# Two-layer graph network on one core: who issues the five loads of weights

## The edit

The five loads are issued by ScalarE, on its own DMA queue, at these places of its ramp: K and Q ahead of everything, V after the high part of graph 1's h1, O after the first half of Q's high part, W1 ahead of the normalisation of graph 4. The waits of the fourth and the fifth load go with them. SP's ramp keeps the order of all that is left.

```diff
--- before.py
+++ after.py
@@ -310,12 +310,6 @@
         @block.sync
         def _(sp):
             n = Counts(sp)
-            def load_w(j):
-                if j >= 3:
-                    sp.wait_ge(w_lo_part, W_PARTS * (j - 2))
-                w = (WkT, WqT, WvT, WoT, W1)[j]
-                sp.dma_start(w_raw[:, j % 3].rearrange("p c e -> p (c e)"), w).then_inc(w_in[j], 16)
-
             def load_bias_columns():
                 sp.dma_start(b_col[:], bias_columns.rearrange("p (b c) -> p b c", b=3)).then_inc(bias_columns_in, 16)
 
@@ -406,15 +400,12 @@
 
             def ramp():
                 load_x_norm(0)
-                load_w(0)
                 load_bias_columns()
                 load_x_res(0)
                 load_x_norm(1)
-                load_w(1)
                 h1_split(0)
                 turn_h1(0)
                 load_x_norm(2)
-                load_w(2)
                 load_adj(0)
                 load_x_norm(3)
                 load_x_res(1)
@@ -425,7 +416,6 @@
                 load_x_norm(4)
                 load_x_res(2)
                 load_adj(2)
-                load_w(3)
                 x_norm_used(1)
                 load_x_norm(5)
                 h1_split(2)
@@ -434,7 +424,6 @@
                 load_x_norm(6)
                 h1_split(3)
                 turn_h1(3)
-                load_w(4)
                 load_bo()
                 h1_split(4)
                 h1T_used(4)
@@ -977,6 +966,12 @@
         def _(act):
             n = Counts(act)
 
+            def load_w(j):
+                if j >= 3:
+                    act.wait_ge(w_lo_part, W_PARTS * (j - 2))
+                w = (WkT, WqT, WvT, WoT, W1)[j]
+                nc.scalar.dma_start(w_raw[:, j % 3].rearrange("p c e -> p (c e)"), w).then_inc(w_in[j], 16)
+
             def high_parts(j, i):
                 act.wait_ge(scales_made, j + 1)
                 cols = slice(i * W_COLS, (i + 1) * W_COLS)
@@ -1102,13 +1097,17 @@
                     nc.scalar.activation(h2_parts[:, u % 2, 0], h2[:], ACT.Copy).then_inc(h2_hi_made, 1)
 
             def ramp():
+                load_w(0)
+                load_w(1)
                 norm_1(0)
                 norm_1_high(0)
                 norm_1(1)
                 norm_1_high(1)
+                load_w(2)
                 high_parts(0, 0)
                 high_parts(0, 1)
                 high_parts(1, 0)
+                load_w(3)
                 norm_1(2)
                 norm_1_high(2)
                 high_parts(1, 1)
@@ -1117,6 +1116,7 @@
                 norm_1(3)
                 norm_1_high(3)
                 evacuate_qk(-1, 2, qk_b_psum, qk_b_lo_made, qk_b_made)
+                load_w(4)
                 norm_1(4)
                 norm_1_high(4)
                 evacuate_qk(-1, 0, qk_a_psum, qk_a_lo_made, qk_a_made)
```

## The program it belongs to

```python
# layer 0: attention over the adjacency
h = jnp.maximum(_layernorm(x, axis=-1), 0.0)
q, k, v = (proj(Wq, bq), proj(Wk, bk), proj(Wv, bv))
scores = jnp.einsum('bhqd,bhkd->bhqk', q, k) * SCALE
scores = scores * (adj + adj)[:, None, :, :]
ctx = jnp.einsum('bhqk,bhkd->bhqd', softmax(scores), v)
x = x + jnp.einsum('bse,fe->bsf', ctx, Wo) + bo
# layer 1: graph attention
h = jnp.maximum(_layernorm(x, axis=-1), 0.0)
Wh = jnp.einsum('bsi,io->bso', h, W)
e = leaky_relu(Wh @ a[:512] + jnp.swapaxes(Wh @ a[512:], 1, 2), 0.2)
attention = jax.nn.softmax(jnp.where(adj > 0.5, e, NEG_INF), axis=1)
x = x + elu(jnp.einsum('bst,bto->bso', attention, Wh))
```

## Where the time went without the edit

| what | value |
|---|---|
| device time, median of 3 runs | 2030.08 us (2029.48 to 2031.93) |
| the profiled execution, its own time | 2030.2 us |
| its span in the trace | 2028.4 us |
| mean granted clock of TensorE | 0.998 of 2.4 GHz |
| VectorE busy | 1760.8 us (87%) |
| ScalarE busy | 1595.0 us (79%) |
| GpSimd busy | 1402.9 us (69%) |
| DMA moved | 258.30 MB, mean 127 GB/s |

### One profiled run, no edit

The page is one execution under the profiler, slowest core; times in us unless marked ns, Lnnn a source line. Parts: engine busy times, 40 slices in busy tenths (PEclk is TensorE's granted clock), DMA queues, the critical chain, the costliest instruction groups (busy, mean ns, idle before and its releaser), DMA issues.

```text
span 2028.4 us, 54468 instructions
## 1 busy us (share of the span) xinstructions
PE 2000.2 (99%) x17508; PEld 1281.8 (63%) x17508; DVE 1760.8 (87%) x4152; ACT 1595.0 (79%) x4491; POOL 1402.9 (69%) x1416
## 2 busy tenths in 40 slices
PE   7999999999999999999999999999999999999997
PEld 6666666666666666666666666666666666666653
DVE  8988888888888888888888888888888888888886
ACT  5778877877787787778778787877888787787885
POOL 3767776776777677677767767776776777677683
PEclk9999999999999999999999999999999999999999
DMA  6555555555555555555555545555555555555553
GB/s 199 132 125 129 132 122 131 123 134 125 126 130 123 130 122 136 123 128 129 125 129 123 135 122 130 126 128 127 124 134 124 130 125 128 127 124 129 118 105 84
DMA packets 611642, 258.30 MB, mean 127 GB/s; under 512 B 545040, under 2 KB 561424, under 8 KB 610960
## 3 DMA queue, kind: packets, MB, share of 16 engines
q1 hardware_dynamic: 611600, 257.78, 53.8%
HBM read 89.92 MB, written 33.55 MB: 61 GB/s over the span
## 4 chain that ended last, share of the span: by engine, by line
PE 97%; DVE 1%; DMA 1%; issue 0%; ACT 0%; POOLq 0%; POOL 0%; SPq 0%; ACTq 0%; DVEq 0%
PE ps_qk_b L739 6%; PE ps_qk_a L739 6%; PE ps_qk_a L742 6%; PE ps_qk_a L740 6%; PE ps_whh L739 5%; PE ps_qk_b L740 5%; PE ps_qk_b L742 5%; PE ps_v_edge L739 5%; PE ps_v_edge L742 5%; PE ps_v_edge L740 5%; PE ps_whh L740 5%; PE ps_whh L742 5%; PE ps_o L740 5%; PE ps_o L739 5%; PE ps_o L742 5%; PE ps_scores L781 5%
## 5 line engine op out<-in xcount | busy, mean ns | idle before, releaser
L1046 ACT ACTIVATE probs<-probs,neg_max 128x128 f32<-128x128 f32 x1024 | 396.2, 406 | 3.2 <-DVE neg_max L1408 3.2
L594 POOL TENSOR_TENSOR w_raw<-probs,w_raw 128x512 f16<-128x512 f32 x128 | 170.9, 1335 | 201.8 <-ACT w_raw L1073 201.8
L594 POOL TENSOR_TENSOR p_parts<-probs,p_parts 128x512 f16<-128x512 f32 x128 | 170.4, 1331 | 201.4 <-ACT p_parts L1073 201.3
L550 POOL TENSOR_TENSOR qk_lo<-qk,qk_hi 128x512 f16<-128x512 f32 x256 | 297.5, 1163 | 11.7 <-DVE qk_hi L1358 11.7
L579 POOL TENSOR_TENSOR probs<-probs,row_inv_scaled 128x512 f32<-128x512 f32 x256 | 262.5, 1047 | 5.9 <-DVE row_inv_scaled L1466 5.8
L1504 DVE SCALAR_TENSOR_TENSOR x<-ps_o,undo,x_res 128x512 f32<-128x512 f32 x128 | 96.1, 751 | 146.5 <-PE ps_o L742 145.5
L1046 ACT ACTIVATION_READ_ACCUMULATOR probs<-probs,neg_max 128x1 f32 x1024 | 211.4, 206 | 0.0
L1348 DVE TENSOR_TENSOR h_parts<-h,h_parts 128x512 f16<-128x512 f32 x256 | 209.9, 820 | 1.1 <-ACT h_parts L1102 1.0
L1004 ACT ACTIVATE edge_relu<-ps_v_edge,wh 128x128 f32<-128x128 f32 x128 | 47.0, 367 | 193.8 <-PE ps_v_edge L860 191.3
L739 PE MATMUL ps_whh<-w1T_lo,h2T 128*128 128x512 f16 x512 | 194.7, 380 | 2.8 <-DVE wh_lo L1350 1.4
L739 PE MATMUL ps_o<-woT_lo,ctxT_hi 128*128 128x512 f16 x512 | 194.1, 379 | 0.8 <-DVE ctxT_lo L1350 0.8
(11 more groups left out here) (149 smaller groups left out, 6387.5 us busy)
## 6 DMA issues: line engine op xcount, KB each, us to landing
x_norm<-in_x SPq DMA_DIRECT2D x128, 256.0 KB, 2.9
x_res<-in_x SPq DMA_DIRECT2D x128, 256.0 KB, 2.9
out<-y SPq DMA_DIRECT2D x128, 256.0 KB, 2.1
adj_sb<-in_adj SPq DMA_DIRECT2D x128, 128.0 KB, 2.1
h1T<-h_parts SPq DMA_TRANSPOSE x128, 3.2
h2T<-h_parts SPq DMA_TRANSPOSE x128, 3.4
w_raw<-in_WkT SPq DMA_DIRECT2D x1, 1024.0 KB, 5.0
w_raw<-in_WqT SPq DMA_DIRECT2D x1, 1024.0 KB, 7.1
```

The costliest lines, as they stand in the source:

```text
L550: nc.gpsimd.tensor_tensor(qk_lo[at], qk[:, f0:f0 + 2], qk_hi[at], ALU.subtract).then_inc(done, 1)
L594: nc.gpsimd.tensor_tensor(p_parts_of(u)[:, 1, heads], probs[:, u % 2, heads], p_parts_of(u)[:, 0, heads], ALU.subtract).then_inc(p_lo_made, 1)
L1046: ins = nc.scalar.activation(probs[:, u % 2, h], probs[:, u % 2, h], ACT.Exp, bias=neg_max[:, u % 2, h:h + 1], accum_out=row_sum[:, u % 2, ...
```

## A guess before measuring

TensorE was taken to bound the kernel from 20.55 us on, so the ramp counts only through the first projection's start. +1.0 (late x_norm(0)) and -0.5 (shorter turn) gave 2030.08 + 0.5 = 2030.6 us, range 2028.2 to 2033.4 us.

## Timing with the edit

The kernel needs nearly the same time, 0.23% more.

The changed kernel takes 2035.50 us (median of 17 runs, 2031.43 to 2037.50) against 2030.13 us (17 runs, 2028.46 to 2033.08) for the kernel before: 5.4 us more, ratio 1.0023 with a 95% interval of 1.0017 to 1.0030. It is slower by 0.23%, clear of the noise, and outside the forecast range (up to 2033.4 us). The ratios of this document are taken over all executions and are not the quotients of the two medians (which here would be 1.0026).

What follows compares the result with a forecast made beforehand.

Steps and rivals of the forecast that it cites:

- the forecast's sum: Whole kernel: +1.0 us for the late x_norm(0), -0.5 us for the shorter turn, +0.5 us in all, 0.02%.
- What bounds the kernel: TensorE from 20.55 us on; the ramp counts only through the first projection, awaiting turned h1 (20.46 us) and WkT's low half (19.00 us).
- The late x_norm(0): Start of ramp: x_norm(0) beside K's weights lands later, moving VectorE's chain back 0 to 1.6 us; counted as +1.0 us.
- Both cases: x_norm(0)'s landing: about 0.7 us later if streams share alike, up to 2.3 us if the weights' larger packets get most engines.
- The turn: Transposing DMA of h1 before the first projection: WvT no longer ahead in its queue, up to 1.5 us back; counted as -0.5 us.
- The clock: TensorE in the ramp: longer idle lowers its clock for a few microseconds; named only in the slow way, no term.
- The strongest slow way: Ramp: x_norm(0) 2.3 us late, turn collides with later-issued WvT, TensorE's clock falls; 2035 us; chance of slower 0.10.
- SP's saved issues: SP's ramp: five issues of about 0.42 us each fall away, but the first projection's two inputs do not wait for SP.

## Review

### Why the prediction was wrong

The forecast was no change: 2030.6 us, with 0.86 for within 0.2% and a range up to 2033.4 us. Measured were 2035.50 us, ratio 1.0023 (1.0017 to 1.0030).

**The main cause.** Loads that had stood in order in one DMA queue now share the DMA engines from two. In the profiled execution that makes TensorE's first projection 3.46 us late (24.01 for 20.55 us), by two parts: graph 0's x_norm lands late and sends the turn of graph 1's h1 (the transposing DMA that the first projection waits for) off 1.77 us late, and the turn, beside the weights of V, takes 7.56 us for 5.88 us. In the idle time ahead of the projection TensorE's clock fell from 2.4 to 1.2 GHz and stayed there for nearly 6 us, which costs another 2.65 us (13.53 for 10.88 us from the first projection to the product with the weights O). That is 6.11 us against the +0.5 us of the forecast's sum (+1.0 for the late x_norm, -0.5 for the turn, nothing for the clock). With K and Q alone on ScalarE the kernel took 2.1 us more (ratio 1.0010), with V, O and W1 alone 2.0 us more (1.0012); neither dropped the clock in its profile.

**What bounds the kernel: right for this change, wrong beside it.** The forecast let a change in the ramp count only through the start of the first projection, which hangs on the turned h1 and the low half of K; here it was the turn. It also had no weight awaited behind that start. That holds on the chain that it was read from, but the next bound stood right beside it: before, the projection with Q started at 25.92 us, straight behind the low half of Q, which VectorE had written by 25.61 us. An earlier first projection could therefore win nothing. With V alone issued early by ScalarE it started 1.35 us sooner, TensorE then waited 1.33 us for Q's low half, and the time did not move (ratio 0.9995, 0.9986 to 1.0004). With K and Q alone on ScalarE it was that half, and not the turn, that held TensorE last: its projection with Q came 1.98 us late. Later turns are awaited too, when a weight load slows them. With V issued early and W1 also issued by ScalarE, beside the turn of graph 3, that turn took 6.9 us for 3.0 us, TensorE stood 1.88 us at 34.76 us, and the first scores came 1.93 us behind those of the kernel before. In the changed kernel itself this was small: its turn of graph 3 took 5.8 us and TensorE waited 0.30 us.

**The late x_norm(0): mechanism right, size too low.** Both cases were worked out, 0.7 us late if the streams share alike and 2.3 us if the larger packets win, with 0 to 1.6 us for VectorE's chain; the sum took +1.0 us. Measured: 2.52 us late, 1.79 us on VectorE, both beyond the worse of the two cases. The turn went off 1.77 us late.

**The turn: the step that failed, with the wrong sign.** "WvT is no longer ahead of that turn in one queue, and may give back up to 1.5 us"; the sum took -0.5 us. Measured: +1.68 us. (And a shorter turn would have given nothing back, by the bound of Q above.) In one queue V stood ahead of the turn and landed at 17.7 us, 2.8 us before it. In two, V lands at 23.2 us and the turn at 23.9 us: they are in flight together almost to the end, and x_res(1), graph 1's load for the residual, which stands ahead of the turn in SP's queue, lands only at 22.8 us. The runs part time from queue: with V issued by ScalarE at 11.65 us, near its old time, the turn still took 7.2 us, and with V in SP's queue ahead of it, issued 2 us later than before, 5.2 us. With V landed before the turn was issued it took 3.3 us. How much of the longer turn is V's and how much is O's, which ScalarE issued at 21.58 us in the changed kernel, no run separates.

**The clock: named, not counted.** The strongest slow way was a late x_norm(0), a collision of the turn with V, and a lower clock, at 2035 us. That is what came, in all three parts and nearly at that time; all that is slower was given 0.10, and the sum had nothing for the clock, the largest of the three terms. The granted clock fell to 0.52 in the 6 us behind the idle stretch. With 15 more idle products that filled the stretch it stayed at 1.00, the first projection began at the same 24.03 us, and the product with O came 2.76 us sooner; the time was 2032.97 us (ratio 1.0014). The idle stretch alone does not decide it: with K and Q back on SP TensorE stood idle for 3.46 us and the clock stayed at 1.00, against 3.33 us and the fall in the changed kernel; of five such stretches of 3.1 to 3.5 us, in one execution each, two were followed by the fall. What decides stays open. The Trainium skill, TensorE: Matmul & The Clock Gate, section "Part 1: The HAM clock gate (the "warmup" mystery)", says that the low level is the default and activity releases it. The changed kernel's trace agrees: at work again from 24.01 us on, TensorE had the full clock back at 29.7 us.

**SP's saved issues: right, worth nothing.** SP lost five issues of 0.4 us, none of them on the chain. The Trainium skill, DMA: Bandwidth & Descriptors, section "Issuing engines are not separate DMA queues", says that issuing from several engines only saves the time of the issue itself, as the transfers run on the same 16 DMA engines. The runs agree and go further: the interleaving costs where the order in one queue had been the right one, 2.1 us for K and Q alone. The Trainium skill, DMA: Bandwidth & Descriptors, section "Queues, rings and completion order", has each DMA engine take turns between the queues packet by packet. What that makes of the sizes stays open: with K cut into rows of 2 KB, as x_norm has them, x_norm(0) still landed at 5.16 us, for 3.55 us before and 6.07 us with rows of 8 KB.

**What stays open.** The two halves cost 2.1 and 2.0 us in the timed runs, and with the clock kept up both together cost 2.2 us, with intervals of about 0.001 each way; the traces show how the start of the first projection adds up, and the timed runs can't confirm each part. The changed kernel's 17 runs spread over 6 us (4.6 us before), at mean clocks of 0.997 to 0.999: the six at 0.997 have a median of 2035.7 us, the seven at 0.999 one of 2034.0 us. In how many of them the clock fell in the ramp stays open, as the mean clock also holds the drain. In the drain the clock was low in the profiled execution before and full in that of the changed kernel, which is worth 1.7 us to the latter; up to there it was 7.34 us behind. That is more than the 5.4 us of the medians, so its profile probably shows one of the costlier ramps; this isn't shown.

### What to carry to other kernels

A DMA queue is also an order of importance: x_norm(0), issued ahead of K in the same queue, landed at 3.55 us, and beside K from another queue at 6.07 us. Before a load moves to a second queue, list every transfer that is in flight beside it and what waits for each, small transfers and transposing ones above all. Where an idle stretch of TensorE grows by a few microseconds, price the fall of its clock as a term of the sum, with a size from rows at either level and with a chance, as it comes in some executions only. Before a gain at one wait is counted, look at what is waited for next: here it was Q's low half, which held TensorE until 25.9 us however early it had started.

### What the runs showed of the hardware

- A transposing DMA of 128 x 1024 two-byte elements took 3.0 to 3.8 us from issue to landing with no load of weights beside it. With 1 MB in flight from the other queue it took 5.7 to 6.9 us (turn of graph 3 beside W1, where ScalarE issued W1), and 7.2 to 7.6 us where SP's own loads stood ahead of it as well (turn of graph 1 beside V). With V and SP's loads all ahead of it in one queue it took 5.2 to 5.9 us.
- Its issue on SP grew in part: 1.9 to 2.5 us for the turn of graph 1 with V in the other queue, 1.24 to 1.34 us with V in its own or landed. For the turn of graph 3 beside W1 it took 1.23 or 1.24 us in six traces and 1.69 us in one.
- A load of 1 MB that left first, at 0.76 us, in ScalarE's queue took 5.6 us to land beside 256 KB from SP's; with those 256 KB ahead of it in a shared queue it had taken 4.98 us.
- TensorE's clock fell in two of five idle stretches of 3.1 to 3.5 us (3.33 and 3.44 us, not in 3.14, 3.29 and 3.46 us).
